# The order of VectorE's first work in a step: gathered maximum, word maxima, second mask

## The chip, the cores and the metric

The kernel runs on one core of one Trainium2 chip. The metric is the time of one execution on the device in microseconds. The engines named below are TensorE (PE in the rows, PEld for its weight loads), VectorE (DVE), ScalarE (ACT), GpSimd (POOL) and SyncE (SP), which issues plain DMAs. A small q behind an engine's name is its sequencer.

## The reference

The input is 8 graphs of 2048 nodes with 256 features (x) and a 0/1 adjacency matrix (adj, 8 x 2048 x 2048, int32). For every node the 25 neighbours of lowest number are taken, and the maximum of their features is formed:

```python
scores = jnp.where(mask, pri, neg_inf)          # pri = -arange(N): low numbers first
vals, idx = jax.lax.top_k(scores, S)            # S = 25
feats = jax.vmap(lambda x, i: x[i])(X, idx)
feats = jnp.where(valid[..., None], feats, neg_inf)
agg = feats.max(axis=2)
agg = jnp.where((degree <= S)[..., None], jnp.maximum(agg, 0.0), agg)
h = jnp.concatenate([X, agg], axis=-1)
out = jax.nn.relu(jnp.einsum('bnf,fo->bno', h, W) + b)
# then x = layernorm(x + out)
```

## The kernel before

The 16384 nodes are 128 tiles of 128 rows. A step function is written once for each engine and is run for every tile; it works on several tiles at once in a software pipeline. In step s the name `one` is tile s - 1, `two` is tile s - 2, `three` is tile s - 3, and so on (`lagged`). All engines run their own instruction stream in the written order; semaphores alone tie them together (`done(engine, semaphore, tile)` waits until that tile's work is signalled).

A node's neighbours come in two ways. The 2048 columns are 16 blocks of 128. Within a pair of blocks the first two neighbours are "slots": ScalarE and VectorE make a 0/1 mask for slot 0 (`first_picks`, L887) and slot 1 (`second_picks`, L596), and TensorE multiplies the masks with the features held in SBUF (`picks`, L1060). Its results come in four chunks of four 256-wide rows, alternating between two PSUM tensors (chunks 0 and 2 in `ps_pick0`, 1 and 3 in `ps_pick1`). What the slots do not hold is found from sums over "words" (`word_sums` on TensorE, L1037 and L1039): VectorE takes the eight largest of each half (`top_words`, L601 and L602), merges them (L803, L808, L816) and makes up to ten row numbers for each node (L823 to L827, `idx`). GpSimd then gathers these rows from HBM with ten indirect DMAs (`gather`, L397, into `rows`, two buffers in turn). Rows 0 to 3, 4 to 7 and 8 to 9 have a semaphore each (`rows_in`).

In the following step the gathered rows of the tile meet the chunks in maxima on VectorE: `first_chunk` (L620: chunk 0 with rows 0 to 3; it waits for those rows and frees `ps_pick0` for TensorE's chunk 2), `meet(three, 1)` (the 128x1024 form of L613: chunk 1 with rows 4 to 7, for which it waits), `next_chunk(three, 1)` (L626, which frees `ps_pick1`), then chunks 2 and 3 the same way (`meet(three, 2)`, which is the 128x512 form of L613, L626, L632 to L641, where `agg` is written and the step ends). So the gather of tile t is asked for in step t + 2 and used in step t + 3, in which VectorE also makes `idx` for tile t + 1, between the maxima.

Other engines hang on this order. TensorE's second half of the transposed mask, `flip(one, 1)` (L1006), waits for `words_read`, because the words of the previous tile sit in the PSUM bank that it overwrites. Behind it in TensorE's stream stand `output` (L1088), the ranks (L1018, L1020) and chunks 2 and 3 of `picks`. ScalarE's `masks(one, 1)` (L872), `first_picks`, `codes` (L882), `columns` (L901) and `signs` (L864) follow from these. When `signs` is done SyncE issues the load of the next adjacency tile (`load_adj`, L290: 128 rows of 8 KB, 1 MB).

Every fourth step VectorE begins with `flags` or `spots` (L672 to L691), and GpSimd with `redo` (L416: it reads a flag and normally does nothing). Every second step GpSimd computes the low part of a piece of the next graph's features (`over`, L387). Nodes with more than 25 neighbours, or with too many that need a gather, are listed and done once per graph, spread over the later steps (`list_work` on VectorE, L504 and others on GpSimd, up to two gathers in a step ahead of `gather`).

Of the kernel before, what the change touches and what calls it, by code (L numbers as in the profile page):

```python
# [40 lines left out]
def build(nc: bass.Bass, x: bass.AP, adj: bass.AP, w: bass.AP, bias: bass.AP, out: bass.AP):  # L41
# [18 lines left out]
    with ExitStack() as ctx:  # L60
# [190 lines left out]
        def lagged(g, p, half, lag):  # L251

            if isinstance(g, int):
                t = KB * g + p - lag
                return Tile(t // KB, t % KB, t // KB % 2, t) if 0 <= t < NT else None
            d = (p - lag) // KB
            return Tile(g + d, (p - lag) % KB, (half + d) % 2, KB * g + p - lag)

        def listed(g, p, half, lag):

            first = (p - lag) % KB == 0
            tile = lagged(g, p, half, lag + KB) if first else None
            return tile if tile and tile.p == 0 else None

        def done(eng, sm, t, ago=0):

            if not isinstance(t, int) or t >= ago:
                eng.wait_ge(sm, t - ago + 1)
# [277 lines left out]
        def _(dve):  # L546
# [46 lines left out]
            def second_picks(three):  # L593
                done(dve, chunk_free[NCH - 1], three.t, 1)
                done(dve, code_done[NQ - 1], three.t)
                dve.tensor_scalar(pick[1][:], code[:, three.p % 2, :, :], CODE - 1.0, None,  # L596
                                  ALU.is_equal).then_inc(pick_done[1], 1)

            def top_words(two, h):
                u = two.p % U  # L600
                free(dve.tensor_reduce(n_rest[:, h, u:u + 1], ps_words[h][:, :, WORDS], AX_X, ALU.add))  # L601
                return free(dve.max(out=most[:, 8 * h:8 * h + 8], in_=ps_words[h][:, :, 0:WORDS]))  # L602

            def arrived(three, j):
                dve.wait_ge(rows_in[three.p % 2][j],
                            16 * len(ROWS_OF[j]) * (three.t // 2 + 1 if isinstance(three.t, int) else twos(three) + 1))
# [9 lines left out]
            def first_chunk(three):  # L616
                far = rows[:, three.p % 2, 0:4, :]
                done(dve, chunk_done[0], three.t)
                arrived(three, 0)
                dve.tensor_tensor(far, chunks[0][:], far, ALU.max).then_inc(chunk_free[0], 1)  # L620
# [47 lines left out]
            def flags(six):  # L668

                r = six.p % (2 * U)  # L670
                done(dve, spot_sum, fours(six), 1)
                then(dve.tensor_tensor(unlike[:], n_absent[:], n_rest[:, 0, :], ALU.add))  # L672
                then(dve.tensor_tensor(unlike[:], unlike[:], n_rest[:, 1, :], ALU.add))
                then(dve.tensor_scalar(unlike[:], unlike[:], float(G), None, ALU.not_equal))
                done(dve, sign_done, six.t + U - 1)
                dve.scalar_tensor_tensor(out=flag[:, 0:U], in0=degree[:, r:r + U], scalar=S + 0.5, in1=unlike[:],
                                         op0=ALU.is_gt, op1=ALU.max).then_inc(flag_ready, 1)
# [105 lines left out]
            def step(g, p, half):  # L783
                one, two, three, six, seven, nine, ten = (lagged(g, p, half, k) for k in (1, 2, 3, 6, 7, 9, 10))
                if six and six.p % U == 0:
                    flags(six)
                if seven and seven.p % U == 0:
                    spots(seven)
                of = listed(g, p, half, 5)
                if of:  # L790
                    list_places(of)
                if three:
                    first_chunk(three)
                if two:
                    done(dve, words_sum, two.t)
                    top_words(two, 0)
                    both = top_words(two, 1)
                if three:
                    second_picks(three)
                if two:  # L800
                    after(both)
                    dve.sem_inc(words_read, 1)  # L802
                    first = free(dve.max(out=most_in[:, 0:8], in_=most[:]))  # L803
                if three:
                    met = meet(three, 1)
                if two:
                    after(first)
                    replaced = free(dve.match_replace(out=most_left[:], in_to_replace=most_in[:, 0:8], in_values=most[:],  # L808
                                                      imm_value=0.0))
                if ten:  # L810
                    inverted = scale_of(ten)
                if three:
                    next_chunk(three, 1, met)
                if two:
                    after(replaced)
                    second = free(dve.max(out=most_in[:, 8:16], in_=most_left[:]))  # L816
                if ten:
                    after(inverted)
                    shift_of(ten)
                if two:  # L820
                    u = two.p % U
                    after(second)
                    free(dve.tensor_scalar(absent[:], most_in[:, 0:G], 0.0, None, ALU.is_equal, ALU.add,  # L823
                                           accum_out=n_absent[:, u:u + 1]))
                    then(dve.tensor_scalar(most_in[:, 0:G], most_in[:, 0:G], float(N), node_end[:, bass.ds(two.g, 1)],  # L825
                                           ALU.min, ALU.subtract))
                    dve.scalar_tensor_tensor(out=idx[:, two.p % 2, :], in0=absent[:], scalar=FOUND, in1=most_in[:, 0:G],  # L827
                                             op0=ALU.mult, op1=ALU.subtract).then_inc(idx_ready, 1)
                list_work(g, p, half)
                of = listed(g, p, half, 24)  # L830
                if of:
                    list_scales(of)
                if three:
                    met = meet(three, 2)
                if nine:
                    residual(nine)
                if three:
                    next_chunk(three, 2, met)
                if nine:
                    counted = statistics(nine)  # L840
                if one:
                    picked_already(one)
                if nine:
                    after(counted)
                    moments(nine)
                of = listed(g, p, half, 22)
                if of:
                    list_residual(of)
                if three:
                    finish(three, halve(three))  # L850
                if p == KB - 1:
                    after(n)
                    fresh()

            steps(dve, step, LIST_LAST)

        @block.scalar
# [332 lines left out]
```

## Time and profile before

| what | value |
|---|---|
| median of 3 runs | 2464.09 us (2461.98 to 2464.9) |
| profiled execution | 2470.3 us, span of the core 2468.7 us |
| PE busy | 2011.7 us (81%) |
| DVE busy | 1906.8 us (77%) |
| POOL busy | 1701.6 us (69%) |
| ACT busy | 1521.7 us (62%) |
| mean granted clock of TensorE | 0.914 |
| 1280 gathers L397, mean of one | 1071 ns |

Of the busy times no engine is near the span. The rows below are to be read as times of a loop that passes between engines: a row of the timeline gives the start in microseconds from the start of the span, the duration, the engine, the line, and in brackets how long the engine had been idle and what ended that.

### The profile page before, as it was taken

How to read it: one execution, taken by the hardware profiler on the slowest of the kernel's cores; microseconds unless marked ns; L12 is line 12 of the kernel's file. 1: busy time of each engine (PE TensorE's matmuls, PEld its weight loads, DVE VectorE, ACT ScalarE, POOL GpSimd, SP SyncE). 2: the span in 40 equal slices, each digit the busy share in tenths (PEclk: the TensorE clock that was granted, in tenths of full speed). 3: DMA queues.
4: the chain of work that ended last, by engine and by line, in shares of the span. 5: the costliest groups of instructions: out<-in, count | busy, mean ns of one | idle time of the engine just before them, and what ended most of it. 6: DMA issues, size and time to landing. Idle time of an engine off the chain costs nothing.

```text
span 2468.7 us, 49499 instructions
## 1 busy us (share of the span) xinstructions
PE 2011.7 (81%) x17928; PEld 1812.1 (73%) x17928; DVE 1906.8 (77%) x4346; ACT 1521.7 (62%) x1810; POOL 1701.6 (69%) x1594
## 2 busy tenths in 40 slices
PE   5788888888888878887888877988888888888862
PEld 4677877777777777776777777877877777777751
DVE  4767767877788877886778877888778887788865
ACT  5566666666666666665666656666666666666620
POOL 6565666777767776776667777677776777667744
PEclk8889999999998999999989999998999999999985
DMA  4233333443433343343344344343343433434322
GB/s 158 92 115 119 109 128 119 122 138 123 139 124 125 120 141 126 121 140 123 112 131 139 118 126 139 119 146 125 120 138 124 137 126 122 146 105 132 104 78 65
DMA packets 146526, 304.44 MB, mean 123 GB/s; under 512 B 41519, under 2 KB 99684, under 8 KB 129015
## 3 DMA queue, kind: packets, MB, share of 16 engines
q1 hardware_dynamic: 73264, 185.23, 21.8%
q0 software_dynamic: 72960, 115.52, 16.7%
q8 instruction: 148, 2.42, 0.4%
q14 instruction: 154, 1.26, 0.2%
HBM read 371.85 MB, written 17.83 MB: 158 GB/s over the span
## 4 chain that ended last, share of the span: by engine, by line
POOL 32%; issue 23%; DMA 21%; DVE 18%; PE 4%; POOLq 2%; ACT 0%; DVEq 0%; SPq 0%; ACTq 0%
POOL rows L397 28%; DMA rows<-in_x_dram,idx 21%; DVE rows L626 4%; DVE ps_pick L613 4%; POOL list_rows L504 3%; DVE most L602 3%; PE ps_pick L1060 1%; POOL xp L387 1%; PE ps_y L1088 1%; DVE most_in L825 1%; DVE idx L827 1%; DVE absent L823 1%; DVE scale L661 1%; DVE n_rest L601 0%; PE ps_y L1106 0%
## 5 line engine op out<-in xcount | busy, mean ns | idle before, releaser
L397 POOL DMA_INDIRECT rows<-in_x_dram,idx x1280 | 1371.4, 1071 | 607.7 <-issue 363.8
L1060 PE MATMUL ps_pick<-xp,pick 128*128 128x256 f32 x8192 | 1086.3, 287 | 56.7 <-DVE rows L626 52.7
L1060 PEld LDWEIGHTS ps_pick<-xp,pick 128*128 128x128 f32 x8192 | 1008.8, 192 | 66.5 <-issue 58.1
L872 ACT CAST mask<-ps_work 128x1024 f16<-128x1024 bf16 x256 | 256.7, 1003 | 350.4 <-PE ps_work L1006 347.7
L894 ACT ACTIVATE rows<-zeros 128x2560 f32<-128x2560 f32 x128 | 299.5, 2340 | 219.1 <-DVE agg L641 218.9
L882 ACT ACTIVATE code<-ps_work 128x512 bf16<-128x512 f32 x512 | 278.5, 594 | 194.3 <-PE ps_work L1020 193.9
L1006 PE MATMUL ps_work<-ident_h,sign_sb 128*128 128x128 bf16 x2048 | 172.1, 233 | 265.0 <-DVEq L802 256.9
L613 DVE TENSOR_TENSOR ps_pick<-ps_pick,rows 128x1024 f32<-128x1024 f32 (+1 forms) x256 | 244.9, 957 | 163.5 <-PE ps_pick L1060 88.0
L620 DVE TENSOR_TENSOR rows<-ps_pick,rows 128x1024 f32<-128x1024 f32 x128 | 156.2, 1220 | 277.2 <-DMA rows<-in_x_dram,idx 269.4
L1006 PEld LDWEIGHTS ps_work<-ident_h,sign_sb 128*128 128x128 bf16 x2048 | 133.4, 104 | 282.8 <-issue 281.4
L1088 PE MATMUL ps_y<-w_sb,hT 128*128 128x256 f32 x1024 | 323.3, 473 | 0.0
L626 DVE TENSOR_TENSOR rows<-ps_pick,rows 128x1024 f32<-128x1024 f32 x256 | 309.6, 1209 | 0.9
L504 POOL DMA_INDIRECT list_rows<-in_x_dram,list_idx x200 | 218.2, 1091 | 87.1 <-issue 84.4
L1088 PEld LDWEIGHTS ps_y<-w_sb,hT 128*128 128x128 f32 x1024 | 236.8, 243 | 39.5
L887 ACT ACTIVATE pick<-code,first_bias 128x2048 fp32r<-128x2048 bf16 x128 | 256.6, 2005 | 0.7 <-PE ps_pick L1060 0.7
L864 ACT ACTIVATE sign_sb<-adj_sb 128x2048 bf16<-128x2048 uint32 x128 | 245.2, 1915 | 6.1 <-DMA adj_sb<-in_adj_dram 6.1
L1018 PE MATMUL ps_work<-mask,rank_in 128*128 128x512 f16 x512 | 196.5, 407 | 7.4 <-ACT mask L872 4.9
L1020 PEld LDWEIGHTS ps_work<-mask,less_h 128*128 128x128 f16 x1024 | 105.3, 103 | 88.2 <-issue 24.1
L596 DVE TENSOR_SCALAR pick<-code 128x2048 fp32r<-128x2048 bf16 x128 | 167.9, 1312 | 0.0
L1037 PE MATMUL ps_found<-value_of,mask 128*128 128x125 f16 x1024 | 138.2, 228 | 11.3 <-DVE picked L590 11.3
L1020 PE MATMUL ps_work<-mask,less_h 128*128 128x128 f16 x1024 | 146.5, 226 | 0.0
L1039 PE MATMUL ps_found<-value_of,picked 128*128 128x125 f16 x1024 | 136.6, 225 | 0.0
(132 smaller groups left out, 2693.8 us busy)
## 6 DMA issues: line engine op xcount, KB each, us to landing
adj_sb<-in_adj_dram SPq DMA_DIRECT2D x128, 1024.0 KB
rows<-in_x_dram,idx POOLq DMA_INDIRECT x1280, 2.5
x_sb<-in_x_dram SPq DMA_DIRECT2D x128, 128.0 KB
out_dram<-res SPq DMA_DIRECT2D x128, 128.0 KB
x_piece<-in_x_dram SPq DMA_DIRECT2D x56, 256.0 KB
list_rows<-in_x_dram,list_idx POOLq DMA_INDIRECT x200, 2.9
list_rows<-in_x_dram SPq DMA_DIRECT2D x1, 2048.0 KB, 10.5
w_sb<-in_L_gnn_W_dram SPq DMA_DIRECT2D x1, 512.0 KB, 11.3
```

What stands on the lines that cost most here:

```text
L397: pool.indirect_dma_start(out=rows[:, b, k, :], out_offset=None, in_=x_rows, in_offset=bass.IndirectOffsetOnAxis(ap=idx[:, b, k:k + 1], ax ...
L504: pool.indirect_dma_start(out=list_rows[:, k, :], out_offset=None, in_=x_rows, in_offset=bass.IndirectOffsetOnAxis(ap=list_idx[:, k:k + 1] ...
L613: return free(dve.tensor_tensor(chunks[c][:, 0:k, :], chunks[c][:, 0:k, :], rows[:, three.p % 2, ROWS_OF[c].start:ROWS_OF[c].stop, :], ALU ...
L626: dve.tensor_tensor(far, chunks[c][:], far, ALU.max).then_inc(chunk_free[c], 1)
L872: act.copy(mask[:, 8 * h:8 * h + 8, :], ps_mask[h]).then_inc(mask_done[h], 1)
L882: act.activation(code[:, b, 4 * q:4 * q + 4, :], ps_group[q][:], ACT.Relu).then_inc(code_done[q], 1)
L887: act.activation(pick[0][:], code[:, two.p % 2, :, :], ACT.Relu, bias=first_bias[:, 0:1]).then_inc(pick_done[0], 1)
L894: act.activation(rows[:, two.p % 2, :, :].rearrange("p k c -> p (k c)"), zeros[:].broadcast_to((P, G * C)), ACT.Copy).then_inc(zeroed, 1)
L1006: last = pe.transpose(ps_mask[h][:, k, :], sign_sb[:, c * P:(c + 1) * P], ident_h[:])
L1020: last = pe.matmul(ps_group[q][:, to, :], less_h[:], mask[:, 4 * q + of, :], start=False, stop=(k == len(more) - 1))
L1060: last = pe.matmul(ps_pick[c % 2][:, o, :], pick[q][:, k, :], xp[:, three.half, k, part, :], start=(k == blocks[0] and part == 0), stop=(k ...
L1088: last = pe.matmul(ps_y[:], hT[:, c, :], w_sb[:, c, :], start=False, stop=(c == 2 * KC - 1))
```

## The change

In VectorE's step the calls `first_chunk(three)` and `second_picks(three)` change places. The step now begins with the slot 1 mask, then the word maxima, then the first maximum with gathered rows. The wait `after(both)` and the signal `words_read` stay where they were written, which is now behind `first_chunk` and no longer behind `second_picks`. Nothing else changes.

```diff
                 if of:
                     list_places(of)
                 if three:
-                    first_chunk(three)
+                    second_picks(three)
                 if two:
                     done(dve, words_sum, two.t)
                     top_words(two, 0)
                     both = top_words(two, 1)
                 if three:
-                    second_picks(three)
+                    first_chunk(three)
                 if two:
                     after(both)
                     dve.sem_inc(words_read, 1)
```

VectorE, a plain step, from the last maximum of the step before (L641, `agg`) on. Names: `ps_found` and `ps_work` hold the word sums, `most` their maxima, `pick<-code` is the slot 1 mask, `rows<-ps_pick,rows` the first maximum with gathered rows. Before:

```order
67 L641 TENSOR_TENSOR agg<-ps_pick,rows 128x256
68 L620 TENSOR_TENSOR rows<-ps_pick,rows 128x1024
69 L601 TENSOR_REDUCE n_rest<-ps_found 128x1
70 L602 MAX most<-ps_found 128x8
71 L601 TENSOR_REDUCE n_rest<-ps_work 128x1
72 L602 MAX most<-ps_work 128x8
73 L596 TENSOR_SCALAR pick<-code 128x2048
74 L803 MAX most_in<-most 128x8
75 L613 TENSOR_TENSOR ps_pick<-ps_pick,rows 128x1024
```

The same place on the same engine after the change:

```order
67 L641 TENSOR_TENSOR agg<-ps_pick,rows 128x256
68 L596 TENSOR_SCALAR pick<-code 128x2048
69 L601 TENSOR_REDUCE n_rest<-ps_found 128x1
70 L602 MAX most<-ps_found 128x8
71 L601 TENSOR_REDUCE n_rest<-ps_work 128x1
72 L602 MAX most<-ps_work 128x8
73 L620 TENSOR_TENSOR rows<-ps_pick,rows 128x1024
74 L803 MAX most_in<-most 128x8
75 L613 TENSOR_TENSOR ps_pick<-ps_pick,rows 128x1024
```

L620 has moved behind five instructions, to just ahead of the merge L803. From L803 on the order is as it was.

VectorE again, a step that begins with `spots` (L686 to L691). Before:

```order
118 L691 TENSOR_SCALAR spot_of<-to,spot 128x128 x4
119 L620 TENSOR_TENSOR rows<-ps_pick,rows 128x1024
120 L601 TENSOR_REDUCE n_rest<-ps_found 128x1
121 L602 MAX most<-ps_found 128x8
122 L601 TENSOR_REDUCE n_rest<-ps_work 128x1
123 L602 MAX most<-ps_work 128x8
124 L596 TENSOR_SCALAR pick<-code 128x2048
```

After:

```order
118 L691 TENSOR_SCALAR spot_of<-to,spot 128x128 x4
119 L596 TENSOR_SCALAR pick<-code 128x2048
120 L601 TENSOR_REDUCE n_rest<-ps_found 128x1
121 L602 MAX most<-ps_found 128x8
122 L601 TENSOR_REDUCE n_rest<-ps_work 128x1
123 L602 MAX most<-ps_work 128x8
124 L620 TENSOR_TENSOR rows<-ps_pick,rows 128x1024
```

The spot work stays in front; the same exchange follows it. The streams of the other engines are the same as before.

## Rows read from the trace of the kernel before

**Rows 1.** The page, the chain that ended last, shares by line.

```profile
POOL rows L397 28%; DMA rows<-in_x_dram,idx 21%; DVE rows L626 4%; DVE ps_pick L613 4%; POOL list_rows L504 3%; DVE most L602 3%; PE ps_pick L1060 1%; POOL xp L387 1%; PE ps_y L1088 1%; DVE most_in L825 1%; DVE idx L827 1%; DVE absent L823 1%; DVE scale L661 1%; DVE n_rest L601 0%; PE ps_y L1106 0%
```

**Rows 2.** Waits, whole span: who, for whom, us in total, times, longest.

```profile
DVE rows L620 <- DMA rows<-in_x_dram,idx: 269.4, 75, 6.8
PE ps_work L1006 <- DVEq L802: 256.9, 93, 6.5
POOL rows L397 <- DVE idx L827: 239.1, 89, 13.2
...
DVE ps_pick L613 <- DMA rows<-in_x_dram,idx: 75.2, 48, 3.7
...
DVE n_rest L601 <- PE ps_work L1039: 4.5, 2, 3.7
```

**Rows 3.** Timeline of GpSimd, five tiles: first gathers, and two eighth ones.

```profile
1194.61 1.00 POOL L397 DMA_INDIRECT rows<-in_x_dram,idx  x1 [0.30 <-issue]
...
1203.94 1.00 POOL L397 DMA_INDIRECT rows<-in_x_dram,idx  x1 [0.31 <-issue]
...
1214.06 1.20 POOL L397 DMA_INDIRECT rows<-in_x_dram,idx  x1 [3.33 <-DVE idx L827]
...
1226.12 1.61 POOL L397 DMA_INDIRECT rows<-in_x_dram,idx  x1 [0.30 <-issue]
...
1234.39 1.00 POOL L397 DMA_INDIRECT rows<-in_x_dram,idx  x1 [0.30 <-issue]
...
1243.88 1.00 POOL L397 DMA_INDIRECT rows<-in_x_dram,idx  x1 [0.30 <-issue]
...
1251.76 1.17 POOL L397 DMA_INDIRECT rows<-in_x_dram,idx  x1 [1.30 <-DVE idx L827]
...
1269.71 1.20 POOL L397 DMA_INDIRECT rows<-in_x_dram,idx  x1 [1.72 <-DVE idx L827]
...
1288.65 2.23 POOL L397 DMA_INDIRECT rows<-in_x_dram,idx  x1 [5.96 <-DVE idx L827]
```

**Rows 4.** Timeline of VectorE over the same tiles.

```profile
1206.18 1.22 DVE L620 TENSOR_TENSOR rows<-ps_pick,rows 128x1024 f32<-128x1024 f32 x1 [6.28 <-DMA rows<-in_x_dram,idx]
...
1208.62 1.24 DVE L596 TENSOR_SCALAR pick<-code 128x2048 fp32r<-128x2048 bf16 x1
...
1209.87 1.21 DVE L613 TENSOR_TENSOR ps_pick<-ps_pick,rows 128x1024 f32<-128x1024 f32 x1
...
1213.05 0.17 DVE L827 SCALAR_TENSOR_TENSOR idx<-absent,most_in 128x10 int32<-128x10 f32 x1 [0.17 <-DVE most_in L825]
...
1223.23 1.21 DVE L620 TENSOR_TENSOR rows<-ps_pick,rows 128x1024 f32<-128x1024 f32 x1
...
1228.47 1.23 DVE L613 TENSOR_TENSOR ps_pick<-ps_pick,rows 128x1024 f32<-128x1024 f32 x1 [1.52 <-DMA rows<-in_x_dram,idx]
...
1244.04 1.23 DVE L620 TENSOR_TENSOR rows<-ps_pick,rows 128x1024 f32<-128x1024 f32 x1 [5.32 <-DMA rows<-in_x_dram,idx]
...
1265.67 1.23 DVE L613 TENSOR_TENSOR ps_pick<-ps_pick,rows 128x1024 f32<-128x1024 f32 x1 [1.49 <-DMA rows<-in_x_dram,idx]
```

**Rows 5.** One line's view of L397: time from issue to landing.

```profile
DMA to landing us min/median/max: 2.2/2.5/4.4
```

**Rows 6.** Timeline of TensorE: the second flip, and the picks of chunk 2.

```profile
1208.91 1.01 PE L1006 MATMUL ps_work<-ident_h,sign_sb 128*128 128x128 bf16 x8 [6.24 <-DVEq L802]
...
1228.85 2.12 PE L1060 MATMUL ps_pick<-xp,pick 128*128 128x256 f32 x16
```

**Rows 7.** Timeline of SyncE: two loads of adjacency tiles.

```profile
1220.48 0.33 SPq L290 DMA_DIRECT2D adj_sb<-in_adj_dram  x1
...
1235.37 0.33 SPq L290 DMA_DIRECT2D adj_sb<-in_adj_dram  x1
```

**Rows 8.** DMA, 1199.0 to 1201.5: every queue's packets, MB, share; gathers issued.

```profile
q1 hardware_dynamic: 106, 0.87, 87.0%
...
rows<-in_x_dram,idx POOLq DMA_INDIRECT x3
```

## The prediction

> **What bounds the kernel now.** I read the chain that ended last first, since no engine is busy for more than 81% of the span. Two entries lead it: GpSimd's gathers with 28% and the landing of gathered rows with 21%, with VectorE's maxima behind them [rows 1]. The waits say how these hang together. VectorE waits 269.4 us in 75 places for gathered rows ahead of L620, GpSimd waits 239.1 us in 89 places for `idx`, and TensorE waits 256.9 us in 93 places for the signal `words_read` ahead of the second flip [rows 2]. So it is a ring: the gather of a tile makes VectorE wait, what stands behind that wait makes the next `idx`, and GpSimd can't gather the next tile before it.
>
> One turn of the ring in numbers, which the reader can follow in the two timelines. The first gather of a tile starts at 1194.61 [rows 3]. L620 starts at 1206.18, 11.57 us later, after a wait of 6.28. L613 follows at 1209.87 (3.69 later), `idx` is ready at 1213.05 + 0.17 = 1213.22 (3.35 later) [rows 4], and the next tile's first gather starts at 1214.06 (0.84 later) [rows 3]. The sum is 19.45 us. The average turn over four tiles, 1214.06 to 1288.65, is 74.59 / 4 = 18.65 us [rows 3].
>
> GpSimd's own work sets a floor for it. From 1214.06 to 1234.39, a step with the `redo` test, it took 20.33 us and didn't wait for `idx` at the end. The tile after it took 17.37 of which 1.0 was waiting (an idle time of 1.30 less the usual gap of 0.30), so 16.4 of work [rows 3].
>
> **The 75 tiles in which L620 waits.** Five instructions leave the part of the ring between L620 and L613. That part is 3.69 us now; L620 itself is 1.22 of it and L803 about 0.1 (an estimate from what L596 leaves of the 1.25 us between L596 and L613), so 2.4 us go [rows 4]. They run in the wait instead, which at 6.28 and 5.32 us is long enough [rows 4]. The mean wait is 269.4 / 75 = 3.6, still over 2.4 [rows 2].
>
> What is late next is the eighth gathered row, for which L613 waits. The eighth gather starts 1203.94 - 1194.61 = 9.33 us after the first, or 1243.88 - 1234.39 = 9.49 [rows 3]. From the start of a gather to its landing the trace has 2.5 us in the middle and 4.4 at most [rows 5]. In the first tile the row is there at 1203.94 + 2.5 = 1206.4, and L613 could start at 1206.18 + 1.3 = 1207.5: all 2.4 us are gained. In the second the row comes at 1246.4 while L620 ends its part at 1244.04 + 1.3 = 1245.3; L613 starts now at about 1247.7, and the gain is 1.3, of which GpSimd's waiting there takes only 1.0 [rows 3, 4]. The mean of 2.4 and 1.0 is 1.7, over 75 tiles 128 us. That is what it would be if nothing else in the ring answered.
>
> **The ring after the change.** It then goes through the eighth row: from the first gather to L613, then 3.35 + 0.84 = 4.19 us to the next. With an ordinary landing L613 starts 9.49 + 2.5 = 12.0 us after the first gather and a turn is 16.2, under GpSimd's 16.4. With the longest landing it is 9.49 + 4.4 = 13.9, and a turn is 18.1. Where L613 waits now, it starts 1228.47 - 1214.06 = 14.41 and 1265.67 - 1251.76 = 13.91 us after the first gather [rows 3, 4]. These are tiles in which L620 does not wait, and the change leaves them alone unless the landing changes.
>
> Which it is depends on the adjacency load. In the 2.5 us from 1199.0 the hardware queue q1 moves 0.87 MB with 87% of the 16 DMA engines, and the gathers' queue q0 has no packet at all, though three gathers were issued [rows 8]. A load issued 1220.48 - 1214.06 = 6.42 us after a tile's first gather delays the rows that L613 needs; one issued 1235.37 - 1234.39 = 0.98 us after it delays those that L620 needs [rows 3, 7].
>
> The Trainium skill (DMA: Bandwidth & Descriptors, section Queues, rings and completion order) says that each DMA engine takes its queues in turn, packet by packet. By that rule a gather would not stand still behind a load, L613 would start at 12.0 in every tile, and the sum would be that of the second rival. The trace does not agree for those 2.5 us.
>
> Do the loads move? `words_read` is now sent as soon as L620 has been started. The flip at 1208.91 began while L596 (1208.62, 1.24 us) was running, though the signal stood behind L596 [rows 4, 6]: a signal isn't held up by the instruction ahead of it. So in a waiting step the flip, and with it ScalarE's chain up to `signs` and the load, moves up by about the same 2.4 us as the gather. The offset between load and gather stays about as it is, or shrinks a little. I therefore take the middle between 12.0 and 13.9, L613 at 13.0, and a turn of 17.2 us. Of four tiles one stays at 20.33 and three come to 17.2: 71.93 against 74.59, 2.66 less, and over 32 such fours 85 us. With 13.9 the three are 17.37, 17.95 and 18.1 and the gain is 0.84 x 32 = 27; with 12.0 they are GpSimd's 16.4, and it is 5.06 x 32 = 162. The four have about 8.1 us of waiting for `idx` (1.0 + 1.4 + 5.7), the whole trace 239.1 / 32 = 7.5 [rows 2, 3], so they stand for it well. This is less than the 128 above, since the turns gained meet the floor of the eighth row and of GpSimd. I take 84.
>
> **The 53 tiles without that wait.** VectorE does the same work in another order. L613 still waits for its row (1.52 us at 1228.47), so it starts when it did. L620 ends 2.4 us later, at about 1226.9 instead of 1224.4, and TensorE's picks of chunk 2 need it; they start at 1228.85 [rows 4, 6], and up to 1.2 us earlier if their stream moves up with the flip. The cover is 0.8 to 1.9 us. If it were gone, the 2.4 us would be TensorE's only, behind L620.
>
> **Small terms.** The mask now stands directly behind `agg`, and the words need their sums: today VectorE waits for these 4.5 us in all, in 2 places [rows 2], and they get less lead, but the mask's 1.2 us run first. I bound this by 0 and 0.3 us a tile where nothing waits behind, and take 0. L596 lengthens a gather that runs beside it: one took 1.61 us at 1226.12, a quiet one 1.00 [rows 3]. The mean of all is 1.07, a surplus of 0.07 x 1280 = 90 us or 0.7 a tile, so nearly every tile pays the 0.6 already; at worst 75 tiles pay it anew (46 us), and I take none, with up to 10 us in the range.
>
> The Trainium skill (SBUF — State Buffer, section SBUF: two separate sides) states that GpSimd and VectorE share a pair of ports which one of them holds for a whole instruction. It speaks against moving a mask from GpSimd's idle time to its busy time, and its price would be those 46 us. The longer gather agrees with it.
>
> **The sum.** The profiled execution took 2470.3 us with a span of 2468.7; the median of the runs is 2464.09, 6.2 lower. 2464 - 84 = 2380.
>
> **Rivals.**
> *The eighth row takes the place of the first four* (a small gain). For it speaks that L613 waits already 48 times [rows 2] and at 13.9 to 14.4 us after the first gather. Then 2464 - 27 = 2437.
> *The loads no longer meet the eighth row.* The offset of 6.42 shrinks, since L613 in waiting tiles gains less than the load does. L613 then stands at 12.0 to 12.5: turns of 16.4 to 16.7, 162 to 133 us less, 2302 to 2331.
> *Slower: the loads meet the eighth row in every tile.* Place: L613. If load and gather drift so that each tile has the 14.41 us of the tile at 1214.06, the three turns are 14.41 + 4.19 = 18.6, four tiles are 20.33 + 55.8 = 76.13, 1.54 more, 49 us over all: 2513. It decides once L613 starts on average later than 13.9 us after the first gather (three turns of 18.09 are what there is now), that is beyond the longest landing in the trace. Against it: half of the tiles have the load 0.98 us after the gather, and nothing in the change pushes it back.
> *It doesn't do what it says*: the word sums aren't there at the start of the step, VectorE waits for TensorE instead, and L620 is merely late. 2464. Against it are the 4.5 us.
>
> **How the numbers follow.** Forecast 0.47, small gain 0.24, large gain 0.15, slower 0.08, no effect 0.06. A measurement of this kernel can tell about 0.2% (5 us) from no change. The range 2325 to 2440 holds the first two and half of the third, some 0.8. Faster 0.86, same 0.06, slower 0.08.
>
> **What would show it.** VectorE's wait at L620 falls from 269.4 to about 269.4 - 75 x 2.4 = 90 us. Its wait for rows at L613 grows from 75 to 110 to 160. GpSimd's wait for `idx` falls from 239.1 to about 150, TensorE's for `words_read` from 256.9 to about 110. The flip begins about 0.3 us after L620 starts. I am wrong if the wait at L613 grows by more than 180 us, if L601 waits for TensorE in many steps, or if GpSimd's gathers get longer on average.

## The result, and the profile after

The changed kernel takes 2332.70 us (median of 4 runs, 2327.99 to 2334.75) against 2463.03 us (4 runs, 2453.75 to 2464.90) for the kernel before. The ratio is 0.9475 with a 95% interval of 0.9447 to 0.9504. That is 130 us less, where 84 were forecast. The profiled execution of the changed kernel took 2327.99 us, its span is 2326.4 us, and the mean granted clock rose from 0.914 to 0.960.

The chain that ended last, from the page of the changed kernel (shares of the span by engine, then by line):

```profile
POOL 55%; issue 26%; DVE 8%; DMA 7%; PE 2%; POOLq 2%; ACT 0%; DVEq 0%; SPq 0%; ACTq 0%
POOL rows L397 46%; POOL list_rows L504 6%; DMA rows<-in_x_dram,idx 6%; DVE ps_pick L613 2%; DVE rows L626 2%; POOL xp L387 2%; PE ps_pick L1060 1%; POOLq L408 1%; PE ps_y L1106 1%; POOLq L416 1%; POOLq L417 0%; DMA list_rows<-in_x_dram 0%; PE ps_y L1088 0%; DVE most_in L825 0%; DVE idx L827 0%
```

The landing of gathered rows had 21% of the chain and has 6% now, the gathers' own issue had 28% and has 46% [rows 1]. The chain runs mostly through GpSimd's work, no longer round the ring of gather, landing and VectorE.

The waits of the changed kernel (who, for whom, us in total, times, longest):

```profile
DVE ps_pick L613 <- DMA rows<-in_x_dram,idx: 164.4, 121, 4.7
PE ps_work L1006 <- DVEq L802: 146.3, 106, 3.8
DVE rows L620 <- DMA rows<-in_x_dram,idx: 133.3, 84, 4.0
...
POOL rows L397 <- DVE idx L827: 103.4, 40, 13.2
```

Against [rows 2]: L620 waits 136 us less, L613 89 us more, GpSimd waits for `idx` 136 us less and in 40 places instead of 89. Most of the 142 us by which the spans of the two profiled executions differ stand in these 136 on GpSimd. They are not the whole account: its gathers L397 became 28 us longer in all, and it stands idle for 32 us less ahead of L387, which comes in the same stretch as the `redo` test. For that last wait the profile names no releaser. The line before the change, and after it:

```profile
POOL xp L387 <- issue: 42.3, 22, 4.0
POOL xp L387 <- issue: 10.0, 8, 2.2
```

One tile of GpSimd's timeline of the changed kernel (start, us, engine, line, operation): its first and its eighth gather, and the first of the next tile.

```profile
1151.54 1.00 POOL L397 DMA_INDIRECT rows<-in_x_dram,idx  x1 [0.31 <-issue]
...
1161.46 1.00 POOL L397 DMA_INDIRECT rows<-in_x_dram,idx  x1 [0.31 <-issue]
...
1167.97 1.14 POOL L397 DMA_INDIRECT rows<-in_x_dram,idx  x1 [0.30 <-issue]
```

VectorE in the tile of 1151.54, TensorE's second flip, and SyncE's loads:

```profile
1155.90 1.23 DVE L596 TENSOR_SCALAR pick<-code 128x2048 fp32r<-128x2048 bf16 x1
...
1157.77 0.67 DVE L602 MAX8 most<-ps_work 128x8 f32<-128x496 f32 x1
1161.16 1.23 DVE L620 TENSOR_TENSOR rows<-ps_pick,rows 128x1024 f32<-128x1024 f32 x1 [2.72 <-DMA rows<-in_x_dram,idx]
...
1163.91 1.23 DVE L613 TENSOR_TENSOR ps_pick<-ps_pick,rows 128x1024 f32<-128x1024 f32 x1 [1.44 <-DMA rows<-in_x_dram,idx]
```

```profile
1161.37 0.61 PE L1006 MATMUL ps_work<-ident_h,sign_sb 128*128 128x128 bf16 x8 [2.50 <-DVEq L802]
```

```profile
1152.49 0.33 SPq L290 DMA_DIRECT2D adj_sb<-in_adj_dram  x1
...
1172.75 0.33 SPq L290 DMA_DIRECT2D adj_sb<-in_adj_dram  x1
```

The mask and the word maxima now fill 1155.90 to 1158.4, in a wait that ends at 1161.16. The flip starts 0.21 us after L620. L613 waits for its row until 1163.91, which is 12.37 us after the first gather and 2.45 us after the eighth was issued. The next first gather, at 1167.97, waited only for the gathers ahead of it. In the loads the tiles go by turns, as in [rows 3, 7]: in the changed kernel one is issued 0.95 us after the first gather at 1151.54, the next 4.78 us after the one at 1167.97.

### The profile page after: what moved, and what is told of

Same layout as the page of the kernel before. It is cut to its first block, busy times and chain, and to the rows that moved or that the text cites. A ratio compares the mean times of both kernels' runs of the same rounds, so it can differ in the third digit from the quotient of the medians.

```text
span 2326.4 us, 49495 instructions
## 1 busy us (share of the span) xinstructions
PE 1933.2 (83%) x17928; PEld 1745.4 (75%) x17928; DVE 1897.8 (82%) x4346; ACT 1519.1 (65%) x1810; POOL 1714.2 (74%) x1594
## 3 DMA queue, kind: packets, MB, share of 16 engines
q0 software_dynamic: 72960, 115.52, 17.2%
## 4 chain that ended last, share of the span: by engine, by line
POOL 55%; issue 26%; DVE 8%; DMA 7%; PE 2%; POOLq 2%; ACT 0%; DVEq 0%; SPq 0%; ACTq 0%
POOL rows L397 46%; POOL list_rows L504 6%; DMA rows<-in_x_dram,idx 6%; DVE ps_pick L613 2%; DVE rows L626 2%; POOL xp L387 2%; PE ps_pick L1060 1%; POOLq L408 1%; PE ps_y L1106 1%; POOLq L416 1%; POOLq L417 0%; DMA list_rows<-in_x_dram 0%; PE ps_y L1088 0%; DVE most_in L825 0%; DVE idx L827 0%
## 5 line engine op out<-in xcount | busy, mean ns | idle before, releaser
L397 POOL DMA_INDIRECT rows<-in_x_dram,idx x1280 | 1399.0, 1093 | 489.5 <-issue 383.9
L1060 PE MATMUL ps_pick<-xp,pick 128*128 128x256 f32 x8192 | 1084.1, 286 | 95.1 <-DVE rows L626 92.0
L1060 PEld LDWEIGHTS ps_pick<-xp,pick 128*128 128x128 f32 x8192 | 1000.9, 190 | 111.9 <-issue 97.0
L613 DVE TENSOR_TENSOR ps_pick<-ps_pick,rows 128x1024 f32<-128x1024 f32 (+1 forms) x256 | 246.4, 963 | 176.9 <-DMA rows<-in_x_dram,idx 164.4
L1006 PE MATMUL ps_work<-ident_h,sign_sb 128*128 128x128 bf16 x2048 | 158.4, 221 | 154.3 <-DVEq L802 146.3
L1088 PE MATMUL ps_y<-w_sb,hT 128*128 128x256 f32 x1024 | 270.7, 412 | 0.0
L620 DVE TENSOR_TENSOR rows<-ps_pick,rows 128x1024 f32<-128x1024 f32 x128 | 155.9, 1218 | 133.7 <-DMA rows<-in_x_dram,idx 133.3
L504 POOL DMA_INDIRECT list_rows<-in_x_dram,list_idx x200 | 202.8, 1014 | 83.5 <-issue 81.8
L1006 PEld LDWEIGHTS ps_work<-ident_h,sign_sb 128*128 128x128 bf16 x2048 | 123.2, 98 | 173.7 <-issue 172.7
L1088 PEld LDWEIGHTS ps_y<-w_sb,hT 128*128 128x128 f32 x1024 | 201.6, 207 | 27.1
L1018 PE MATMUL ps_work<-mask,rank_in 128*128 128x512 f16 x512 | 188.3, 391 | 8.5 <-ACT mask L872 5.9
L596 DVE TENSOR_SCALAR pick<-code 128x2048 fp32r<-128x2048 bf16 x128 | 158.9, 1241 | 7.8 <-issue 5.5
```

The source lines that it names most:

```text
L397: pool.indirect_dma_start(out=rows[:, b, k, :], out_offset=None, in_=x_rows, in_offset=bass.IndirectOffsetOnAxis(ap=idx[:, b, k:k + 1], ax ...
L504: pool.indirect_dma_start(out=list_rows[:, k, :], out_offset=None, in_=x_rows, in_offset=bass.IndirectOffsetOnAxis(ap=list_idx[:, k:k + 1] ...
L613: return free(dve.tensor_tensor(chunks[c][:, 0:k, :], chunks[c][:, 0:k, :], rows[:, three.p % 2, ROWS_OF[c].start:ROWS_OF[c].stop, :], ALU ...
L1006: last = pe.transpose(ps_mask[h][:, k, :], sign_sb[:, c * P:(c + 1) * P], ident_h[:])
L1060: last = pe.matmul(ps_pick[c % 2][:, o, :], pick[q][:, k, :], xp[:, three.half, k, part, :], start=(k == blocks[0] and part == 0), stop=(k ...
L1088: last = pe.matmul(ps_y[:], hT[:, c, :], w_sb[:, c, :], start=False, stop=(c == 2 * KC - 1))
```

## The experiments

Each is an edit of the changed kernel unless it says otherwise. Besides the time two offsets are compared, which I worked out from the start times in the timelines of each run: from a tile's first gather to the issue of the adjacency load near it, and from the first gather to the 128x1024 form of L613. They are medians over tiles 10 to 117; behind the first stands the share of tiles in which it is over 5 us. A median of the first offset stands between two groups of tiles: in the kernel before, the even tiles have the load some 6 us after the first gather and the odd ones some 3, in the changed kernel 3.7 and 2.0. The times of e5, e6, e9 and e11 (and of e7 further down) are of 2 runs each, up to 6 us apart.

| kernel | time, us | load after first gather | L613 after first gather |
|---|---|---|---|
| before | 2463.0 | 4.4 us (42%) | 13.9 us |
| changed | 2332.7 | 3.2 us (8%) | 12.6 us |
| mask alone first (e1) | 2434.3 | 5.0 us (50%) | 13.7 us |
| words alone first (e2) | 2345.4 | 3.1 us (6%) | 12.7 us |
| signal early (e3) | 2327.6 | 1.5 us (1%) | 12.5 us |
| signal late (e4) | 2450.3 | 5.6 us (77%) | 13.8 us |
| load late (e10) | 2431.8 | 6.5 us (77%) | 13.6 us |
| small load: before (e5) | 2314.8 | 3.4 us | 12.2 us |
| small load: changed (e6) | 2316.6 | 1.5 us | 12.4 us |
| small load: signal late (e9) | 2350.5 | 5.6 us | 12.8 us |
| small load: mask alone first (e11) | 2314.2 | 4.0 us | 12.5 us |

### The two halves of the change

e1: the mask alone.

```diff
                 if three:
                     second_picks(three)
+                if three:
+                    first_chunk(three)
                 if two:
                     done(dve, words_sum, two.t)
                     top_words(two, 0)
                     both = top_words(two, 1)
-                if three:
-                    first_chunk(three)
```

> One half of the change: only the slot 1 mask stands ahead of the first maximum with gathered rows, the word maxima and their signal stay behind it. Theory (the wait for the first four rows is a part of the ring between gathers, and what is moved into it is gained): L596 gives 1.2 of the 2.4 us, and the adjacency load keeps its place behind the signal, so about half the gain or a little less, 2464 - 60 = 2404 (2385 to 2425). Rival (the gain came from the word maxima's signal, which moves the adjacency load off the eighth gathered row): next to nothing, 2450 to 2464.

Measured: 2434.31 us, ratio 0.9928 (0.9906 to 0.9949), against 2453.74 for the kernel before in the same comparison.

e2: the words alone.

```diff
-                if three:
-                    second_picks(three)
                 if two:
                     done(dve, words_sum, two.t)
                     top_words(two, 0)
                     both = top_words(two, 1)
                 if three:
                     first_chunk(three)
+                if three:
+                    second_picks(three)
```

> The other half: the word maxima stand ahead of the first maximum with gathered rows, the mask stays behind it, and the signal words_read is sent once L596 has been started (1.2 us after L620 instead of at once). Theory (time in the ring): 1.2 us of the ring, as in the other half, 2404 (2385 to 2425), and the two halves add up to the whole. Rival (the load's place matters as well): the signal comes 1.2 us earlier against the gathers here, so this half is worth clearly more than the other, 2350 to 2380.

Measured: 2345.35 us, ratio 0.9554 (0.9523 to 0.9585).

The two halves take about the same time out of the ring, 1.2 to 1.3 us each, and they gain 0.7% and 4.5%. The theory I had predicted with, time in the ring, does not fit this; it expected 2404 for both (2385 to 2425). Neither half fell into a range of the rival either: 2434 lies between the two theories, and 2345 is 5 us under the 2350 to 2380 that the load's place was given. The order of the two halves is the rival's. The halves differ in one more thing: with the words in front the signal `words_read` comes earlier against the gathers, with the mask in front it does not.

### Moving the signal alone

e3: the signal ahead of `first_chunk`; e4: the signal behind `meet(three, 1)`.

```diff
                     both = top_words(two, 1)
+                    after(both)
+                    dve.sem_inc(words_read, 1)
                 if three:
                     first_chunk(three)
                 if two:
-                    after(both)
-                    dve.sem_inc(words_read, 1)
                     first = free(dve.max(out=most_in[:, 0:8], in_=most[:]))
```

> The changed kernel with words_read sent ahead of the first maximum with gathered rows, that is before the wait for the rows and not after it. Theory (what is left is GpSimd's own work, 55% of the chain): TensorE's wait for the signal, 146 us, nearly vanishes, but the time stays within 0.5%, 2320 to 2340. Rival (the place of the adjacency load decides): the load comes up to 3 us earlier against the gathers, at or before the first of them, and the wait at L620 or L613 changes with it: over 20 us either way.

Measured: 2327.64 us, ratio 0.9493 (0.9459 to 0.9528), no different from the change. TensorE's wait for the signal is nearly gone (26.6 us of 146.3 are left) and no time came of it. Two waits of TensorE and VectorE in e3:

```profile
PE ps_pick L1060 <- DVE rows L626: 175.9, 132, 4.5
...
DVE rows L620 <- DMA rows<-in_x_dram,idx: 104.4, 73, 3.7
```

TensorE now runs ahead and waits for VectorE at L1060 instead (it was 92.0 us, 78 times, in the changed kernel). The load comes another 1.7 us earlier and L613 starts as it did, 12.5 us after the first gather, so the gain from an earlier load was already had.

```diff
                 if two:
                     after(both)
-                    dve.sem_inc(words_read, 1)
                     first = free(dve.max(out=most_in[:, 0:8], in_=most[:]))
                 if three:
                     met = meet(three, 1)
                 if two:
+                    dve.sem_inc(words_read, 1)
                     after(first)
```

> The changed kernel with words_read sent only when L613 has been started, some 2.5 us later against the gathers, so that the flip, ScalarE's chain and the adjacency load are late by as much; VectorE's order of work is that of the change. Theory (the load's offset from a tile's first gather fell from 6.4 to about 4.6 us in the blocked tiles, which freed the eighth row): the offset goes back up, L613 starts 13.5 to 14.4 us after the first gather instead of 12.6, and 40 to 70 of the 130 us are lost, 2370 to 2400. Rival (only the 2.4 us taken from the ring count, wherever the load is): within 10 us of the changed kernel, 2325 to 2345.

Measured: 2450.27 us, ratio 0.9990 (0.9965 to 1.0015). With VectorE's work in the new order and only the signal late, the whole gain is gone; I had expected half of it to go. Its waits:

```profile
PE ps_work L1006 <- DVEq L806: 322.4, 127, 5.0
...
DVE ps_pick L613 <- PE ps_pick L1060: 171.9, 91, 4.6
POOL rows L397 <- DVE idx L827: 170.7, 72, 13.1
DVE ps_pick L613 <- DMA rows<-in_x_dram,idx: 167.2, 117, 4.7
```

Two causes are mixed here. The load is issued 5.6 us after the first gather and not 3.2, and TensorE's chunk 2 is late as well (171.9 us of waiting, against 12.2 in the changed kernel).

### Taking the load away

In these the load brings only the first 128 of 2048 columns from the second tile on. The rest stays that of the first tile, so this part of the input is left out of what is computed. The instructions are the same, but the data are not: the gathers' queue moves 97.1 MB in the same 72960 packets, where it moves 115.5 with the whole load. So these kernels have gathers that are a sixth lighter as well, and what they gain over the others is not the load's alone.

```diff
-                sp.dma_start(adj_sb[:], adj_rows[bass.ds(now.t * P, P), :]).then_inc(adj_in, 16)
+                wide = N if isinstance(now.t, int) and now.t == 0 else P
+                sp.dma_start(adj_sb[:, 0:wide], adj_rows[bass.ds(now.t * P, P), 0:wide]).then_inc(adj_in, 16)
```

> The kernel before, with only the first 128 of 2048 columns of the adjacency tile loaded from the second tile on (64 KB instead of 1 MB; the rest stays that of the first tile, so the output is not the reference's; all other work is as it was). Theory (the load keeps the gathers' packets waiting, and that is what L620 waits for): the wait at L620 falls from 269 us to under 60, the order of the work hardly matters any more, and the time comes near GpSimd's own work, 2260 to 2310, the same within 1% as the changed kernel with the small load. Rival (L620 waits for GpSimd's issue of the rows, not for the load): the wait stays over 150 us and the time over 2400.

Measured: 2314.76 us, ratio 0.9392 (0.9346 to 0.9438).

> The changed kernel with the same small adjacency load (the output is not the reference's for the same reason). Theory: within 1% of the kernel before with the small load, since without the load the ring goes through the eighth row in both orders, 9.5 us of issue and 2.5 us of landing; 2250 to 2300, L613 starts 12.0 us after the first gather. Rival (the order matters by itself): faster than the kernel before with the small load by more than 60 us.

Measured: 2316.61 us, ratio 0.9400 (0.9353 to 0.9446).

> The kernel with the mask alone moved, with the small adjacency load (output not the reference's for the same reason). With the full load it gained 0.7% only. Theory A (what it gains in the ring it loses to the load): 2305 to 2325, like the kernel before and the changed one with the small load. Theory B (the late flip holds it back): over 2350.

Measured: 2314.17 us, ratio 0.9410 (0.9355 to 0.9466).

Without the large load the three orders are the same within 0.2%. So the order of VectorE's work is worth nothing where the load does not stand in the way; the 130 us exist only in the company of the load. (Where GpSimd's own work is the bound, as it is here, a shorter ring could not show.) e11 also answers whether the late second flip is what holds e1 back: TensorE still waits 203 us for the signal there (275 in e1), and the time is that of the others. The kernel before is 148 us slower with the large load than without, the changed one 16. The times of e5 and e6 are a little higher than expected (2260 to 2310 and 2250 to 2300), L613 starts at 12.4 us in e6 and not at 12.0, and in e5 the wait at L620 is not under 60 us as I had written:

```profile
DVE rows L621 <- DMA rows<-in_x_dram,idx: 172.0, 96, 4.9
...
DVE ps_pick L614 <- DMA rows<-in_x_dram,idx: 88.3, 78, 3.6
POOL rows L398 <- DVE idx L828: 81.7, 35, 13.2
```

These 172 us are harmless: VectorE arrives early at its first maximum, since its steps are no longer late, and waits for GpSimd's issue (the median of L620's start is 7.8 us after the first gather, against 9.8 in the kernel before). GpSimd waits only 81.7 us for `idx`.

> The kernel of the late signal (words_read behind L613) with the small adjacency load of 128 columns (the rest of the tile stays that of the first, so the output is not the reference's). It tells apart what the late signal costs. Theory A (the late signal hurts because it pushes the adjacency load onto the eighth gathered row): with the load gone the loss goes too, 2310 to 2340, like the other two with the small load. Theory B (it hurts because TensorE's flip, and behind it ranks and chunks 2 and 3, come late and with them the end of VectorE's step): the loss stays, 2400 to 2440.

Measured: 2350.5 us, ratio 0.9558 (0.9503 to 0.9613), between the theories. The late signal costs 34 us without the load (2350.5 against 2316.6) and 118 us with it (2450.3 against 2332.7). Most of e4's loss is thus the load's place, and a smaller part TensorE's lateness. The pair also answers a rival that the table leaves open, that TensorE's clock makes the difference: the mean granted clock was 0.941 in e4's profiled execution and 0.945 in e9's, which took 2442 and 2349 us.

### Holding back the load

A new semaphore is raised at the end of VectorE's step, and SyncE waits for it before the load. The programs of the other engines are left as they are, but for the raising of the semaphore. In SyncE's own stream the smaller transfers of a step (128 KB of `x_sb`, 128 KB of `out`, every second step 256 KB of `x_piece`) stand behind the load and come later with it.

```diff
+        step_end = sem("step_end")
...
                 done(sp, sign_done, now.t, 1)
+                done(sp, step_end, now.t, 1)
...
                     finish(three, halve(three))
+                dve.sem_inc(step_end, 1)
```

> The changed kernel with only the adjacency load held back: SyncE also waits until VectorE's step has ended (a new semaphore), some 3 us later than now, so that it is issued about 6 us after a tile's first gather instead of 3; the signal words_read and all engines' work keep their order. Theory A (the load's place is what counts): the eighth row is late again, L613 starts over 13.3 us after the first gather, 2370 to 2430. Theory B (TensorE's and VectorE's loop counts): within 15 us of the changed kernel, 2325 to 2350.

Measured: 2431.83 us, ratio 0.9891 (0.9845 to 0.9937). The later load, with the small transfers behind it, takes back 99 of the 130 us, 2 us more than the top of what theory A gave (2370 to 2430). A tile of this run, whose lines stand two further down than in the changed kernel: GpSimd's first and eighth gather, SyncE's load, VectorE's L613 (here L615).

```profile
1143.79 1.26 POOL L399 DMA_INDIRECT rows<-in_x_dram,idx  x1 [0.47 <-issue]
...
1153.99 1.00 POOL L399 DMA_INDIRECT rows<-in_x_dram,idx  x1 [0.30 <-issue]
```

```profile
1149.54 0.33 SPq L292 DMA_DIRECT2D adj_sb<-in_adj_dram  x1
```

```profile
1157.95 1.23 DVE L615 TENSOR_TENSOR ps_pick<-ps_pick,rows 128x1024 f32<-128x1024 f32 x1 [4.48 <-DMA rows<-in_x_dram,idx]
```

The load is issued 5.75 us after the first gather and L613 starts 3.96 us after the eighth one, 14.16 after the first. In the changed kernel's tile above these are 0.95, 2.45 and 12.37 us; over all tiles the medians of the first and the last are 6.5 against 3.2 and 13.6 against 12.6. Who waited for whom in e10:

```profile
DVE ps_pick L615 <- DMA rows<-in_x_dram,idx: 281.0, 128, 4.8
...
POOL rows L399 <- DVE idx L829: 170.9, 73, 5.2
PE ps_work L1009 <- DVEq L804: 105.2, 69, 4.5
...
DVE ps_pick L615 <- PE ps_pick L1063: 20.1, 17, 2.6
```

GpSimd waits 67 us more for `idx` than in the changed kernel. VectorE waits 281 us for the eighth row, against 164; that sum alone would not tell, since it is 298 in e6, where VectorE comes early. TensorE was not late: it waited 105 us for the signal, less than in the changed kernel, and VectorE waited for its chunk 2 for 20.1 us only (12.2 in the changed kernel). So its lateness can't be what cost the 99 us. ScalarE waited 17.9 us for the held-back loads, in 2 places (6.3 in the changed kernel), the longer one before the first gathers, which start at 33.5 us here and at 31.7 in the changed kernel.

The tiles of e10 show the same among themselves. I sorted them by how long after the first gather their load is issued, and took the start of L613 after the eighth gather (medians, tiles in which it waits for rows): 2.6 us where the load comes at 3 to 5 us, 3.4 at 5 to 7, 4.8 beyond 7. In e9, where the load is as late but small, the tiles with 5 to 7 us have 2.5. So it is a large load some 5 us or more after the first gather that delays the eighth row, by 1 to 2 us.

### The mask's price on GpSimd

e7 computes the mask twice.

```diff
+                then(dve.tensor_scalar(pick[1][:], code[:, three.p % 2, :, :], CODE - 1.0, None, ALU.is_equal))
                 dve.tensor_scalar(pick[1][:], code[:, three.p % 2, :, :], CODE - 1.0, None,
                                   ALU.is_equal).then_inc(pick_done[1], 1)
```

> The changed kernel with the slot 1 mask computed twice in a row at the start of VectorE's step. Theory (GpSimd's work is what bounds the changed kernel in most tiles, and each mask lengthens the gather beside it by 0.6 us): VectorE's 1.3 us more a step are hidden, but GpSimd's gathers get longer by 128 x 0.6 = 77 us in all and the time follows with most of it, 2380 to 2410. Rival (GpSimd is not lengthened by it, or not bound): 2330 to 2350, and L397's mean stays at 1093 ns.

Measured: 2402.24 us, ratio 0.9747 (0.9700 to 0.9794), 70 us over the changed kernel, as expected. The gathers' group of the changed kernel, and then that of e7 (busy us, mean ns, idle before):

```profile
L397 POOL DMA_INDIRECT rows<-in_x_dram,idx x1280 | 1399.0, 1093 | 489.5 <-issue 383.9
```

```profile
L397 POOL DMA_INDIRECT rows<-in_x_dram,idx x1280 | 1481.9, 1158 | 488.9 <-issue 386.8
```

Two gathers of e7, and the two masks beside them:

```profile
1213.95 1.85 POOL L397 DMA_INDIRECT rows<-in_x_dram,idx  x1 [0.30 <-issue]
1216.10 1.71 POOL L397 DMA_INDIRECT rows<-in_x_dram,idx  x1 [0.30 <-issue]
```

```profile
1214.46 1.22 DVE L596 TENSOR_SCALAR pick<-code 128x2048 fp32r<-128x2048 bf16 x1
1215.71 1.23 DVE L597 TENSOR_SCALAR pick<-code 128x2048 fp32r<-128x2048 bf16 x1
```

A gather beside a mask takes 1.7 to 1.85 us and not 1.00. The mean of the 1280 gathers grows by 65 ns, 83 us over all. VectorE's own 1.2 us a step are hidden: GpSimd waits 100.8 us for `idx` (103.4 in the changed kernel). The trace agrees with the Trainium skill (SBUF — State Buffer, section SBUF: two separate sides), by which one of the two engines holds a shared pair of ports for a whole instruction.

### A version that beats both

e8 makes `idx` complete ahead of every maximum with gathered rows. The diff, shortened at the dots (there the other lines of the merge are set close together, above the maxima):

```diff
                     both = top_words(two, 1)
-                if three:
-                    first_chunk(three)
                 if two:
                     after(both)
                     dve.sem_inc(words_read, 1)
                     first = free(dve.max(out=most_in[:, 0:8], in_=most[:]))
-                if three:
-                    met = meet(three, 1)
...
                     dve.scalar_tensor_tensor(out=idx[:, two.p % 2, :], in0=absent[:], scalar=FOUND, in1=most_in[:, 0:G],
                                              op0=ALU.mult, op1=ALU.subtract).then_inc(idx_ready, 1)
+                if three:
+                    first_chunk(three)
+                    met = meet(three, 1)
+                    next_chunk(three, 1, met)
```

> A further step: the whole making of idx (word maxima, their merge, the ten row numbers) stands ahead of the first maximum with gathered rows, so that no wait for gathered rows lies between the words and the next gather. Theory (the changed kernel still loses 103 us in which GpSimd waits for idx, of which 13 are the start): the ring is cut, GpSimd waits under 30 us, and the time falls by 60 to 85 us to about 2250 to 2275; VectorE pays some 0.5 us more a step, since small instructions that depend on each other now stand back to back. Rival (the zeroing of rows or VectorE's own length takes over): 2300 to 2340.

Measured: 2275.53 us (4 runs, 2271.14 to 2278.72), ratio to the kernel before 0.9237 (0.9202 to 0.9273), 57 us less than the changed kernel; the expectation was 2250 to 2275. Its gathers by releaser, and its chain:

```profile
L397 POOL DMA_INDIRECT rows<-in_x_dram,idx x1280 | 1404.4, 1097 | 404.4 <-issue 376.7 <-DVE idx L819 24.2 <-DVE again L687 1.2
```

```profile
POOL 38%; DVE 23%; issue 22%; PE 9%; DMA 5%; POOLq 2%; ACT 1%; DVEq 0%; SPq 0%; ACTq 0%
```

GpSimd's wait for `idx` is down to 24.2 us, of which 13 are the start. The ring is cut.

## Why the prediction was right or wrong

**What bounds the kernel.** Right in the large: the ring of gather, landing and `idx` was the bound, and with it relaxed GpSimd's work is. The gain stands mostly in GpSimd's wait for `idx`, 239.1 to 103.4 us.

**The first four rows.** The 2.4 us are hidden in the wait as said, and L620's wait fell, but to 133.3 us and not 90, since it waits 84 times and no longer 75. This term is not what gains the time: e5 and e6 show the order worth nothing without the load, and e1 shows half of the exchange worth 0.7% with it.

**The eighth row.** It was named as what is late next, and L613's wait grew from 75.2 to 164.4 us (110 to 160 forecast). The landing that the prediction gave it, 2.5 us and at most 4.4 [rows 5], was not its own: in the trace of the kernel before only gathers nine and ten of a tile, in half of the tiles, have a landing time. Where L613 waited for the eighth row there, it started 4.6 us after that gather in the median and 6.1 at most. So 13.9 us was not the longest that this row can take, as the 14.41 in the prediction's own rows already said.

**The step that was mis-sized** is "The offset stays about as it is, or shrinks a little". From it came L613 at 13.0 us and turns of 17.2. The offset fell from 4.4 to 3.2 us in the median, and the tiles over 5 us from 42% to 8%; L613 starts at 12.6. The text held the reason against itself: it moved the signal, and so the load, by 2.4 us in a waiting tile and by 1.2 in the others, but the gather by 1.7 and by nothing. A load that gains more than the gather comes earlier against it, and off the eighth row. With 12.6 the text's own sum gives three turns of 12.6 + 4.19 = 16.8, four tiles 20.33 + 50.4 = 70.7, 3.9 less, 124 us over all; measured were 130. That this comes so near is in part luck. With the mean of L613's start, 12.83 instead of the median, the same sum gives 102 us; the turn with the `redo` test was held at 20.33 and shrank too, from 19.3 to 18.5 us in the mean; and GpSimd waits for `idx` in only 40 places now, so that most turns are set by its own work and not by L613 + 4.19. The direction was right, and the number is within the range because the range took in half of the rival of the larger gain. That rival had named the mechanism, the offset that shrinks, at 133 to 162 us, and lies nearer than the forecast.

**The tiles without a wait** were called left alone "unless the landing changes". It did change: with the load earlier, L613 starts earlier in them as well, and e10 shows how much depends on it.

**The other rivals.** The loads did not meet the eighth row in every tile, and the word sums were there in time: L601 waits for them 9.5 us in 6 places, against 4.5 in 2. The small gain (27 us) did not occur either, but e1 and e10 show that it was the right size for its case: with the load 5.0 and 6.5 us after the first gather they are 19 and 30 us below the kernel before as it was run beside them (2453.7 and 2461.7).

**The signals.** GpSimd's wait for `idx` 103.4 (about 150 forecast), TensorE's for `words_read` 146.3 (about 110), the flip 0.21 us behind L620 (0.3). The gathers did get longer on average, 1093 against 1071 ns or 28 us in all, which had been put at up to 10 us in the range. It was named as a sign of being wrong, and it came. Of the 128 masks, 105 overlapped a gather of L397 in the kernel before, and all 128 do now: 23 used to fall into other time of GpSimd.

**The queues.** The trace of the changed kernel shows the same as [rows 8]. In the 2.5 us from 1154.0, behind the load issued at 1152.49:

```profile
q1 hardware_dynamic: 109, 0.89, 92.8%
q0 software_dynamic: 2, 0.00, 0.0%
...
rows<-in_x_dram,idx POOLq DMA_INDIRECT x3
```

The prediction held this against the Trainium skill (DMA: Bandwidth & Descriptors, section Queues, rings and completion order), as if its packet were one of the 8 KB packets of the profile. But the page calls a packet a group of 9 to 17 descriptors, typically, and says that an engine drains a whole one before it turns to the next queue. The load has 128 rows of 8 KB for 16 engines, 8 for each. If such a row is one descriptor, which no run shows, an engine could take its whole share in one turn, and the gathers would stand still by the rule. So the traces do not speak against the rule, and that L613 would start at 12.0 us did not follow from it. Even without the large load it starts at 12.2 to 12.8. Why the gathers' packets stand still is left open, as no run here looked inside the queues.

## What to carry to other kernels

An instruction that is taken out of a ring may gain through a side effect: a signal sent earlier moved a large load to a place where less waits for what it holds up. Where small gathers and a large load share the DMA engines, compare the load's issue with the first gather of each tile before counting microseconds on the compute engines, and test it by holding back the load. And when one engine's product starts the next round (here `idx`), make it ahead of every wait for the round before.

## What was not expected of the hardware

The 1 MB load keeps the gathers' queue nearly without packets for 2.5 us at least. The order of VectorE's work matters by 130 us with that load and by 2 us, no more than the runs differ, without it (2314.8 and 2316.6 us). A load of 64 KB in place of 1 MB, with the lighter gathers that came with it, took 148 us off the kernel before, though the DMA engines together are busy for less than half of the time in every slice of its page. What counts is where the load's burst falls in the tile, not its share of the whole.

The times to landing in the profile's view of L397 do not show any of this. In the changed kernel it says:

```profile
DMA to landing us min/median/max: 2.2/2.4/3.5
```

The longest was 4.4 us before the change [rows 5], but it is 4.1 in e5, without the large load, and only the ninth and tenth gathers of a tile are in it. The delay of the eighth row shows in the start of L613 alone.
